# Two-part mixture of experts: order of stores, pad fills and loads, the engine that finds the result places, and the buffers of the late gathers

## The edit

Four things change, all in how the first mixture is ordered.

- SyncE fills only the early pads ahead of the first eight block loads, and waits only for the early table; the late pads are filled behind those eight loads, and the waits for the late table and pads stand at the first late block.
- In the loop of loads, a half ring of results is stored after the fourth and the eighth load of a turn, where it was after the first and the fifth.
- `find_homes`, which turns the scattered positions into places among the results, leaves VectorE (where it stood in `make_tables` ahead of the table's semaphore) and is done by GpSimd after it has sent all rows.
- The gathers of groups 4 and 5 write to parts of `catB` and `uT` and no longer wait for earlier groups to be added; that of group 6 writes to `travel` and waits for two added groups instead of four.

```diff
-        YK = [in_gram[0:3:2], in_travel[0:2], in_travel[2:4], in_gram[1:4:2], in_travel[0:2], in_travel[2:4], in_gram[1:4:2]]
-        YK_FREE = (0, 0, 0, 0, 2, 3, 4)
+        YK_FREE = (0, 0, 0, 0, 0, 0, 2)
...
+        YK = [in_gram[0:3:2], in_travel[0:2], in_travel[2:4], in_gram[1:4:2],
+              *[[buf[:, g * GW:(g + 1) * GW] for g in (5, 6)] for buf in (catB, uT)], in_travel[0:2]]
...
-        got_of = [(0, 3), (0, 3), (0, 3), (1, 1), (2, 1), (3, 1), (0, 4)]
+        got_of = [(0, 1), (1, 3), (1, 3), (1, 3), (2, 1), (3, 1), (0, 2)]
...
             def first_experts_load():
-                for part in range(2):
-                    fill_pads(0, part, slots_of[part])
-                sp.wait_ge(R[0]["tab"], 2)
-                sp.wait_ge(R[0]["pads"], 16 * 2 * E)
+                fill_pads(0, 0, slots_of[0])
+                sp.wait_ge(R[0]["tab"], 1)
+                sp.wait_ge(R[0]["pads"], 16 * E)
...
                         if u == last_early:
                             source = slots_of[1]
+                            sp.wait_ge(R[0]["tab"], 2)
+                            sp.wait_ge(R[0]["pads"], 16 * 2 * E)
...
-                        if not (isinstance(q, int) and q == 0) and u in (0, UNR // 2):
+                        if not (isinstance(q, int) and q == 0) and u in (UNR // 2 - 1, UNR - 1):
                             keep_results(q - 1, 2 * u // UNR)
...
                 body(0, None, slots_of[0])
+                fill_pads(0, 1, slots_of[1])
...
+            def find_homes(part):
+
+                tiles = slice(part * EARLY * ROW, (EARLY * ROW, NPIX)[part])
+                nt = tiles.stop - tiles.start
+                room = H[:, :, :].rearrange("p n c -> p (n c)")
+                at = room[:, 0:nt]
+                back = room[:, nt:E * nt].rearrange("p (e n) -> p e n", n=nt)
+                third = (E - 2) // 2
+                for k in range(2):
+                    steps.order(po.tensor_copy(at, pos_all[:, k, tiles]))
+                    for e in range(1, E):
+                        steps.mark(po.tensor_scalar(back[:, e - 1, :], at, float(e * REGION), leap_of[part][:, e - 1:e],
+                                                    ALU.is_ge, ALU.mult))
+                    steps.wait()
+                    steps.order(po.tensor_tensor(back[:, 0:third, :], back[:, 0:third, :], back[:, third:2 * third, :], ALU.add))
+                    for i in (*range(third), E - 2):
+                        steps.order(po.tensor_tensor(at, at, back[:, i, :], ALU.subtract))
+                    steps.order(po.tensor_scalar(home[:, k, tiles], at, float(part * PART_BLKS[0] * BLK), None, ALU.add))
...
             send_two_ways()
+            po.wait_ge(R[0]["tab"], 2)
+            for part in range(2):
+                find_homes(part)
             for g in range(GROUPS - ROW_SLOTS, GROUPS):
                 po.wait_ge(s_scat[g % ROW_SLOTS], sent(0, g))
-            po.wait_ge(R[0]["tab"], 2)
...
-                if r == 0:
-                    q1.wait()
-                    find_homes(q1, part)
                 v.tensor_copy(tab_r[:, j0:j0 + n], rj[:, 0:n]).then_inc(s["tab"], 1)
```

More of the change, by code:

```diff
@@ L235, in build @@
         end_b = sb("end_b", [P, E])
-        leap = sb("leap", [P, E])
+        leap_of = [sb(f"leap{part}", [P, E]) for part in range(2)]
         MAXB = max(PART_BLKS)
@@ L1546, in offer_counts @@
                 v.tensor_copy(seen_g[:, :], seen[:, :]).then_inc(R[r]["tot"], 1)
[L1548 to L1560, removed]
             def make_tables(q1, r, part=0):
@@ L1564, in make_tables @@
                 n = PART_BLKS[part] if r == 0 else NBLK[1]
-                j0 = part * PART_BLKS[0]
+                j0, leap = part * PART_BLKS[0], leap_of[part]
                 if r == 0 and part == 0:
```

## The computation

```python
# x: (128, 128, 7, 7); t: 6272 tokens of 128 values, in the kernel 49 pixels x 128 images
t = t + ffn0(layernorm(t))
x = from_tokens(t, x)
x = x + conv_block(layernorm_over_channels(x))

def ffn0(x):                                   # E = 8 experts, TOP_K = 2, float32
    logits = x @ router_w + router_b
    top_w, sel = top_k(logits, 2); top_w = softmax(top_w)
    tok_w = zeros(T, E) with top_w at sel
    for each expert e:                         # only for the tokens that chose it, in the kernel
        gate, up = split(x @ Wgu[e] + bgu[e], 2)
        acc += ((up + 1) * gate * sigmoid(1.702 * gate) @ Wd[e] + bd[e]) * tok_w[:, e]
```

## Where the time went without the edit

| What | Value |
|---|---|
| time, median of 3 runs | 825.97 us |
| the profiled execution: its time, its span | 825.48 us, 823.2 us |
| routing stage, 60 to 128 us: TensorE, VectorE, GpSimd busy; granted clock | 44.12, 50.18, 51.56 us; 0.58 |
| handover to the experts, 128 to 152 us: TensorE, VectorE, GpSimd busy | 4.18, 12.01, 18.48 us |
| expert stage, 168 to 344 us: TensorE, VectorE, ScalarE busy; granted clock | 152.94, 113.64, 137.38 us; 1.00 |
| TensorE idle before the transposes (L1128, both mixtures), ended by early block loads | 60.0 us, 34 times |
| the same, ended by late block loads | 27.3 us, 24 times |
| SyncE issuing the eight late pad fills (L451) | from 139.77 us on, 8.18 us in all |
| last GpSimd gather of the early part begins | 342.16 us |
| last result of the experts (L1633) begins | 353.27 us |
| convolution stage, 365 to 422 us: TensorE, VectorE, GpSimd busy; granted clock | 35.85, 32.26, 44.29 us; 0.76 |

### One profiled run, no edit

How to read it: one execution, slowest core, us unless ns; L and a number is a source line. 1 busy time by engine, 2 the same in 40 slices (tenths; PEclk the granted TensorE clock), 3 DMA queues, 4 the chain that set the end, 5 groups by cost and what they waited for, 6 DMA issues and landing times.

```text
span 823.2 us, 18545 instructions
## 1 busy us (share of the span) xinstructions
PE 628.2 (76%) x4524; PEld 534.1 (65%) x4525; DVE 478.2 (58%) x1788; ACT 471.0 (57%) x1667; POOL 319.7 (39%) x399
## 2 busy tenths in 40 slices
PE   2888553588888888828348999299999862899994
PEld 2567442588788888813223555199999861899994
DVE  4488676466666666697540144536777754365562
ACT  2466351677778777727446233268777631577662
POOL 4057777730000577517740000000044355366663
PEclk9855555699999999968769999669999975899998
DMA  6811211332323444424322011553133353433330
GB/s 235 246 35 54 76 60 64 98 103 75 76 77 78 113 127 124 107 78 137 96 86 75 1 45 45 158 177 96 52 126 119 101 181 136 107 106 102 101 100 10
DMA packets 87423, 81.91 MB, mean 99 GB/s; under 512 B 12212, under 2 KB 75320, under 8 KB 87108
## 3 DMA queue, kind: packets, MB, share of 16 engines
q1 hardware_dynamic: 76884, 58.36, 24.4%
q0 software_dynamic: 10480, 22.87, 8.9%
HBM read 43.83 MB, written 37.81 MB: 99 GB/s over the span
## 4 chain that ended last, share of the span: by engine, by line
PE 49%; DVE 12%; DMA 9%; issue 8%; POOL 7%; ACT 7%; SPq 6%; DVEq 1%; ACTq 0%; POOLq 0%
PE ps L1136 11%; PE ps L1152 7%; PE ps L1298 5%; DMA XB<-expert_slots 4%; POOL travel L691 4%; ACT gram_dn L954 3%; DMA XB<-expert_slots_late 3%; PE ps L1079 3%; PE ps L1040 3%; PE ps L1279 2%; PE ps L1071 2%; PE ps L1128 2%; PE ps L1223 2%; SPq L454 2%; PE ps L1325 2%
## 5 line engine op out<-in xcount | busy, mean ns | idle before, releaser
L1136 PE MATMUL ps<-xT,uT 128*128 128x128 f32 x1344 | 183.3, 280 | 0.0
L1136 PEld LDWEIGHTS ps<-xT,uT 128*128 128x128 f32 x1344 | 166.9, 195 | 1.0
L1128 PE MATMUL ps<-ident,XB 128*128 128x128 f32 x168 | 48.7, 290 | 55.3 <-DMA XB<-expert_slots 42.8
L954 ACT ACTIVATE gram_dn<-ps 128x128 f32<-128x128 f32 x256 | 66.6, 314 | 31.3 <-PE ps L1283 31.3
L691 POOL DMA_INDIRECT gram_dn<-expert_results,home x42 | 40.6, 967 | 112.6 <-DMA expert_results<-HT_A 100.1
L650 POOL DMA_INDIRECT expert_slots<-pads,pos x12 | 12.3, 1026 | 184.7 <-DVE pos L1493 173.6
L812 ACT ACTIVATE hid<-ps,uT 128x128 f32<-128x128 f32 x224 | 64.1, 369 | 33.9 <-PE ps L1136 33.9
L789 ACT ACTIVATE xT<-ps 128x128 f32<-128x128 f32 x168 | 47.6, 283 | 55.1 <-PE ps L1128 48.9
L806 ACT ACTIVATE gate<-ps,uT 128x128 f32<-128x128 f32 x224 | 70.0, 364 | 9.7 <-PE ps L1136 8.6
L1620 DVE SCALAR_TENSOR_TENSOR hid<-ps,uT,gate 128x128 f32<-128x128 f32 x224 | 67.6, 343 | 10.3 <-ACT gate L806 10.2
L676 POOL DMA_INDIRECT out<-O,dest x56 | 55.7, 995 | 42.5 <-POOL dest L662 24.3
(11 more groups left out here) (283 smaller groups left out, 1335.8 us busy)
## 6 DMA issues: line engine op xcount, KB each, us to landing
XB<-expert_slots SPq DMA_DIRECT2D x56, 130.0 KB, 2.1
expert_results<-HT_A SPq DMA_DIRECT2D x28, 256.0 KB
XB<-expert_slots SPq DMA_DIRECT2D x63, 66.0 KB, 1.9
XB<-expert_slots_late SPq DMA_DIRECT2D x49, 66.0 KB, 2.1
tokens<-X SPq DMA_DIRECT2D x7, 448.0 KB, 4.1
travel<-attention_x SPq DMA_DIRECT2D x32, 98.0 KB
travel<-attention_xf SPq DMA_DIRECT2D x32, 98.0 KB
gu_y<-in_wtab SPq DMA_DIRECT2D x1, 3088.0 KB, 16.5
```

Of the source, the lines that this page charges most:

```text
L954: ins = act.activation(gram[u][:, 4 * b + m, :], ps[b][:, m * P:(m + 1) * P], ACT.Relu, accum_out=gsum[u][:, at:at + 1])
L1128: nc.tensor.transpose(ps[u % 2][:, 0:BLK], XB[u][:, 0:C], ident[:, :]).then_inc(s["T"], 1)
L1136: ins = mm(ps[2 + u % 4][:, c * BLK:(c + 1) * BLK], WB[u % W_SLOTS][:, c * P:(c + 1) * P], xT[u % 2][:, :], start=True, stop=True)
```

## Forecast, written ahead of the run

A chain of three links was taken to bound the kernel: handover, expert stage with TensorE waiting for loads, GpSimd's late gathers. 10 + 25 + 9 = 44 us, taken as 43 us off, gave 783 us, between 771 and 798 us.

## Measured

The kernel now needs 5.9% less time.

The changed kernel takes 777.43 us (median of 4 runs, 776.79 to 778.11) against 826.13 us for the kernel before, run beside it (median of 4); the ratio is 0.9407, with a 95% interval of 0.9385 to 0.943. The profiled execution has a span of 774.9 us against 823.2 us, 48.3 us less.

A forecast was written before the change was run, and what follows sets the result against it.

The forecast's parts named there:

- the term of the expert stage: Blocks of the experts: without TensorE's load waits, 0.9 us saved in four blocks, 25 us over all.
- The handover: Routing to first expert blocks: first blocks about 6 us earlier, early find_homes about 4 us less, 10 us in all.
- free step of 1.51 us: Expert stage before the change: three blocks of every four follow each other at 1.51 us.
- About five blocks of lead: Loop of loads: results stored three loads later leave SyncE about five blocks of lead.
- The late gathers: GpSimd after the experts: gathers begin some 3 us behind the last result instead of 12 us, 9 us less.
- The rival, that find_homes on GpSimd is so slow that the gathers start late: GpSimd: 56 operations over 2 us each, holding VectorE's port; gathers end near 833 us; slower by over 0.2%: chance 0.02.
- SyncE's issues of about 1 us for a load: Expert stage: issues of 1.04 us a load leave some stalls, 795 us; called likelier than the slower case.

## Looking back

### Why the prediction was right

The measured time was 777.43 us; 783 us had been predicted, between 771 and 798 us. The sum behind it took 44 us away, where the traces show 48.3 us, and most of the difference is the term of the expert stage. The main cause of the 48.7 us is where SyncE stores the results inside its loop of loads. SyncE is one list in order: before the change it stopped until four results were ready right behind the first load of each half turn, and the next load was issued behind that stop, when TensorE was only two blocks away from needing it. TensorE stood still in every fourth block. With the later stores alone the kernel of before took 795.54 us, and with the stores put back in the changed kernel the time rose from 777.43 to 811.07 us. The path from the first product to the last result took 200.0 us before, 170.8 us with the later stores alone and 170.9 us in the changed kernel.

Point by point:

- **The handover, predicted at 10 us: 11.2 us.** The prediction let the first blocks start 6 us earlier, as find_homes no longer held back the late table by 3.6 us and the way behind the table grew shorter, and took about 4 us more from the early find_homes in the routing stage. The late table came 8.3 us earlier (137.71 us instead of 145.97 us), and the way from it to the first product shrank from 7.3 to 4.4 us. ScalarE bound there, as forecast, though 4.4 us behind the table and not about 3. With find_homes on VectorE again the kernel took 784.63 us (+7.2), and with the late pads filled ahead of the loads again 785.74 us (+8.3). In the traces these two moved the first product by 7.0 us and by 8.8 us, 2.1 us of the latter ahead of the late table, mostly by TensorE's granted clock in the routing stage, and 6.7 us by the fills. Together the change was worth 11.2 us here, not 13.7, because they overlap: in the kernel before, SyncE issued the fills from 139.77 us on, while VectorE was still at the late find_homes until 145.97 us. Some 1.3 us of the 11.2 are not the change's: with find_homes on VectorE again the routing code is that of before, and the late table was ready at 144.71 us and not at 145.97 us; TensorE's granted clock from 60 to 96 us was 0.64 there and 0.59 before.
- **The expert stage, predicted at 25 us: 29.1 us.** The mechanism was right and this term was mis-sized. The prediction took four blocks before as 6.9 us, from one group of four that is among the shorter ones; over 88 blocks of the stage they took 7.10 us. Its free step of 1.51 us was right: the changed kernel turns a block every 1.45 us and loses some 0.3 to 0.6 us more once in eight, 6.01 us for four blocks. The stall was thus worth 1.1 us in four blocks and not 0.9 us.
- **"About five blocks of lead", which the prediction gave as what the later stores bring,** was more than is needed. With the stores moved by one load instead of three the kernel took 777.56 us. The load behind the store came 1.1 us too late, and one block more of lead is worth 1.45 us.
- **The late gathers, predicted 9 us less: 8.0 us.** They begin 4.0 us behind the last result, not 3. GpSimd is still busy with the early gathers then: it works from 245.78 to 373.04 us without a pause, as forecast. That accounts for 0.6 us, since with the stores put back, where GpSimd stood idle and waited for the last store, the distance was 3.4 us. With the old buffers the kernel took 785.28 us (+7.9), and GpSimd waited 8.3 us for VectorE.
- **The rival, that find_homes on GpSimd is so slow that the gathers start late, did not come true.** The 56 operations took 24.2 us, 0.4 us each and not over 2, in a time when GpSimd had nothing else to do: it still waited 49 us afterwards. (Gathers that begin 10 us later than before would by the prediction's own rows have ended near 836 us, not 833 us.) VectorE hardly suffered in that stretch: its weight copies took 364 ns against 360 ns later on. The Trainium skill, in "SBUF — State Buffer", section "Who interferes with whom", says that VectorE in certain copy modes and GpSimd lock each other out of a shared pair of ports for a whole instruction. Whether these copies met such a lock no row shows; if they did, it cost VectorE little, since 4 ns in each of 17 copies is less than 0.1 us.
- **SyncE's issues of about 1 us for a load** left no stall standing: each load still takes 1.04 us of SyncE, and four of them with a store take 5.5 us of the 6.0 us that four blocks last. That is a narrow margin, though, and it could bind next if the blocks became faster; no run tried that.

The four parts, each put back alone, cost 33.6, 7.9, 7.2 and 8.3 us, 57.0 us in all against the 48.7 us of the change. The traces show where most of the excess comes from. In three of these kernels (stores, buffers and fills put back) the late table was 2.9, 2.1 and 2.1 us late, 7.1 us in all. Of that, 2.1, 1.8 and 1.8 us arose where TensorE had the lower granted clock in one batch of the routing stage, ahead of anything that the edit touched: in two of them 14 router matmuls took 3.15 us instead of 1.73 us. The two parts of the handover were worth 2.5 us less together, and the expert stage with the stores put back took 201.7 us against 200.0 us in the kernel before, 1.7 us. That makes 11.3 us, where the four spans exceed the change by 9.3 us; the 2 us between them stay open, and so does why the clock differed.

### What to carry to other kernels

On an engine that only issues transfers, the order of the list is a schedule: a wait for results in front of a load makes that load as late as the results. Ask of every wait on such a queue which transfer stands behind it and how many blocks ahead of its use it is issued, and move the wait until the lead covers the landing time; past that, more lead brought nothing here. When parts of a change are priced one by one from single traces, look at TensorE's granted clock ahead of the edit first: here it moved three spans of four by 2 to 3 us. Work whose product is needed late belongs on an engine that idles until then, and parts that hold back the same instruction are not worth the sum of their single prices.

### What the runs showed of the hardware

- A load of 66 KB costs SyncE about 1.04 us to issue, with its value load and waits (four loads: 4.06 to 4.24 us), while it lands 1.9 us after its issue (the median of the early loads before the change). So the issuing engine, and not the transfer, comes near to being the limit: the changed kernel moved 115 GB/s in the expert stage with its DMA engines 45% busy.
- TensorE's granted clock in the routing stage differs between executions of the same code: from 50 to 57 us it was 0.74 in the changed kernel and 0.50 in the one with both fills ahead of the loads, whose code is the same there, and the same 14 matmuls took 1.73 us and 3.15 us.
- Most of the 98 gathers on GpSimd show 0.94 us and then 0.30 us of "issue" (time in which the profile shows nothing that the engine waited for), 1.25 us apiece and 1.30 us on average over the row, and land 2.6 us (median) after their start. The Trainium skill, "Perfetto Trace Analysis", section "DMA Instruction — SWDGE (GPSIMD)", says that the time recorded for such an instruction is the making of its descriptors and not the transfer; the trace agrees as far as the record ends before the landing, with 0.94 us recorded and 2.6 us until landing. The row's length went by the number of its instructions here, 98 in 127.3 us; that fewer of them would shorten the stage that now follows the experts is likely and wasn't tried.
